# Query products, rows' moments and the last block's output products moved in a macaron layer kernel

### Which function is being tuned?

```python
def attention(hidden):                       # S0 = 0, vec0 = 0, 16 heads of 8
    ctrl = hidden @ W_ctrl + b_ctrl          # update gate, angles, candidate, q, k, v, alpha, beta, output gate
    def step(carry, x):
        vec, St = carry
        vec_new = u * rot(vec @ W_block, angle) + (1 - u) * c
        delta = vt - einsum('bhij,bhi->bhj', St, kt)
        S_new = at * St + bt * kt[..., :, None] * delta[..., None, :]
        read = einsum('bhij,bhi->bhj', S_new, qt)
        return (vec_new, S_new), (vec_new, read)
    m, vread = rmsnorm(reads, per head), rmsnorm(vec_states)
    return (concatenate([m, vread]) @ W_out + b_out) * sigmoid(og_in)

x = x + 0.5 * ffn(layernorm(x))              # router, top 2 of 8 experts, SwiGLU of width 512
x = x + attention(layernorm(x))
x = x + 0.5 * ffn(layernorm(x))
```

### Which lines change?

- In `between`, all blocks but the last: the multiplications of the query products (`query_terms`) come ahead of the wait for the read norms; their sums stay where they were.
- The moments of rows of block n - 1 are taken in `recurrence` of block n, ahead of its first read sum; before, those of blocks 0 to 2 were taken behind the last recurrence.
- Last block: the picks of the router's first half come ahead of the read norms; the squares of the first 96 steps' reads are taken ahead of those of the last 32; the product of the query norms no longer waits for the squares; the vector and bias products go into two free banks of `gate_up_ps`, ahead of the norms; the gated output, its sum into X and the moments go by halves, and the router's transposes of the last block wait half by half.
- All blocks: the memory is transposed half by half.

```diff
--- before.py
+++ after.py
@@ -390,6 +390,7 @@
         q_state_ready, addends_ready, decays_ready = sem("q_state_ready"), sem("addends_ready"), sem("decays_ready")
         reads_ready, reads_squared, reads_std, mem_ready, memT_ready = (
             sem(n) for n in ("reads_ready", "reads_squared", "reads_std", "mem_ready", "memT_ready"))
+        last_rows = sem("last_rows")
         vstd_ready, rv_ready, yv_ready, y_taken, weights_ready = (
             sem(n) for n in ("vstd_ready", "rv_ready", "yv_ready", "y_taken", "weights_ready"))
 
@@ -489,11 +490,13 @@
             def scores_of(u, phase, order):
                 for kind, n in order:
                     if kind == "T":
-                        if phase:
+                        if phase == 0:
+                            pe.wait_ge(x_in[n], 16)
+                        elif n + 1 < NB:
                             pe.wait_ge(att_free, n + 2)
-                        else:
-                            pe.wait_ge(x_in[n], 16)
                         for half in range(2):
+                            if phase and n + 1 == NB:
+                                pe.wait_ge(last_rows, half + 1)
                             pe.wait_ge(turn_free, u + 1)
                             for b in range(4):
                                 last = pe.transpose(turn[:, u % 2, b * P:(b + 1) * P], X[:, n * B + 4 * half + b, :],
@@ -676,6 +679,13 @@
                 u += 1
                 assert u == STAGE_USES + (n > 0)
 
+            def y_without_memory(n, half, to):
+
+                pe.wait_ge(yv_ready, 2 * n + half + 1)
+                pe.matmul(to, ident, yv[:, 4 * half:4 * half + 4, :].rearrange("p b d -> p (b d)"),
+                          start=True, stop=False)
+                pe.matmul(to, ones[0:1, :], over(lc[0:1, L_BOUT:L_BOUT + D], 1, 4), start=False, stop=False)
+
             def project(n, U):
 
                 u = 0
@@ -701,10 +711,17 @@
                     last.then_inc(turned, 1)
                     u += 1
 
-                pe.wait_ge(reads_squared, n + 1)
+                y_banks = [bank(U + 9 + half) for half in range(2)]
+                if n + 1 == NB:
+                    y_banks = [gate_up_ps[:, 2 + half, :] for half in range(2)]
+                    pe.wait_ge(states_kept, (len(PARTS) - 1) * (n + 1) + KEPT_CREDIT)
+                    for half in range(2):
+                        y_without_memory(n, half, y_banks[half])
+
                 pe.wait_ge(q_ss_ready, n + 1)
                 pe.wait_ge(turn_free, U + u + 1)
                 pe.matmul(bank(U + u)[:, 0:P], ident, q_ss[:, n % 2, :], start=True, stop=False)
+                pe.wait_ge(reads_squared, n + 1)
                 for j in range(HD):
                     last = pe.matmul(bank(U + u)[:, 0:P], reads_sq[:, j, :], ident, start=False, stop=(j == HD - 1))
                 last.then_inc(turned, 1)
@@ -720,8 +737,8 @@
                     last.then_inc(turned, 1)
                     u += 1
 
-                pe.wait_ge(mem_ready, 2 * (n + 1))
                 for half in range(2):
+                    pe.wait_ge(mem_ready, 2 * n + half + 1)
                     pe.wait_ge(turn_free, U + u + 1)
                     for k in range(4):
                         b = 4 * half + k
@@ -731,14 +748,12 @@
                     u += 1
 
                 for half in range(2):
-                    pe.wait_ge(yv_ready, 2 * n + half + 1)
                     pe.wait_ge(turn_free, U + u + 1)
-                    pe.matmul(bank(U + u), ident, yv[:, 4 * half:4 * half + 4, :].rearrange("p b d -> p (b d)"),
-                              start=True, stop=False)
-                    pe.matmul(bank(U + u), ones[0:1, :], over(lc[0:1, L_BOUT:L_BOUT + D], 1, 4), start=False, stop=False)
+                    if n + 1 < NB:
+                        y_without_memory(n, half, y_banks[half])
                     pe.wait_ge(memT_ready, 2 * n + half + 1)
                     for k in range(4):
-                        last = pe.matmul(bank(U + u)[:, k * D:(k + 1) * D], memT[:, 4 * half + k, :],
+                        last = pe.matmul(y_banks[half][:, k * D:(k + 1) * D], memT[:, 4 * half + k, :],
                                          mem_w[:, :], start=False, stop=(k == 3))
                     last.then_inc(turned, 1)
                     u += 1
@@ -1081,8 +1096,15 @@
             def memory_out(n, U, more):
                 u = 4
 
+                t0 = 0
+                if not more:
+                    root(0, 1)
+                    t0 = PARTS[3] * CK
+                    act.wait_ge(terms_used, READS * n + 3 * CK + 4)
+                    act.activation(reads_sq[:, :, 0:t0], reads[:, 0:t0].rearrange("p t j -> p j t"), ACT.Square)
                 act.wait_ge(reads_ready, n + 1)
-                act.activation(reads_sq, reads.rearrange("p t j -> p j t"), ACT.Square).then_inc(reads_squared, 1)
+                act.activation(reads_sq[:, :, t0:], reads[:, t0:].rearrange("p t j -> p j t"),
+                               ACT.Square).then_inc(reads_squared, 1)
                 act.wait_ge(turned, U + u + 1)
                 act.activation(read_norms[:, :], src(U + u, 0, 1), ACT.Sqrt, bias=eps_read,
                                scale=1.0 / HD).then_inc(reads_std, 1)
@@ -1090,8 +1112,6 @@
                 act.sem_inc(turn_free, 1)
                 if more:
                     place_values(n + 1)
-                else:
-                    root(0, 1)
                 u += 1
                 for half in range(2):
                     act.wait_ge(mem_ready, 2 * n + half + 1)
@@ -1270,7 +1290,6 @@
                     picks(0, 0)
                     rows_spreads(1, 0)
                 else:
-                    rows_moments(3, 1)
                     rows_spreads(1, 1)
                 dve.wait_ge(turn_free, u + RING_CREDIT)
                 picks(1, phase)
@@ -1507,7 +1526,7 @@
                                       ALU.mult)
                 link(dve.tensor_copy(kb_end[:, :, :, CK - 1], kb_c[:, :, CK - 1]))
 
-            def dots(a, outs, d0):
+            def dot_terms(a, outs, d0):
 
                 a_c, kb_c, at, made = by_step(a), by_step(kb), 0, []
                 flat = "p c r i -> p c (r i)"
@@ -1519,6 +1538,10 @@
                                              kb_c[:, :, 0:n_r, :].rearrange(flat), ALU.mult)
                     made.append((buf, outs[d - d0][:, :, d:]))
                 link(last)
+                return made
+
+            def dot_sums(made):
+
                 for buf, out_d in made:
                     last = dve.tensor_reduce(out_d, buf, AX.X, ALU.add)
                 link(last)
@@ -1528,18 +1551,25 @@
                 if n:
                     dve.wait_ge(states_kept, kept(n - 1, 4))
                 raw = [by_step(kk_raw[:, d, :]) for d in range(3)]
-                dots(k_t, raw, 1)
+                dot_sums(dot_terms(k_t, raw, 1))
                 for d in range(1, CK):
                     last = dve.tensor_tensor(by_step(kk[:, (d - 1) * P:d * P])[:, :, d:], raw[d - 1][:, :, d:],
                                              by_step(rk[:, d - 1, :])[:, :, d:], ALU.mult)
                 link(last)
 
-            def query_products(n):
+            def query_raw():
+                return [qk[:, :, 0::CK + 1]] + [by_step(qk_raw[:, d, :]) for d in range(3)]
+
+            def query_terms(n):
 
                 dve.wait_ge(qk_squared, n + 1)
+                return dot_terms(q_t, query_raw(), 0)
+
+            def query_products(n, made):
+
                 at_distance = [qk[:, :, CK * d::CK + 1] for d in range(CK)]
-                raw = [at_distance[0]] + [by_step(qk_raw[:, d, :]) for d in range(3)]
-                dots(q_t, raw, 0)
+                raw = query_raw()
+                dot_sums(made)
                 for d in range(1, CK):
                     last = dve.tensor_tensor(at_distance[d], raw[d][:, :, d:],
                                              by_step(decay[:, d - 1, 1:])[:, :, d:], ALU.mult)
@@ -1631,6 +1661,8 @@
                     if c == ANGLES_AT[n]:
                         angles(n + 1)
 
+                    if n and c == sum_at(n)[0]:
+                        rows_moments(n - 1, 1)
                     if c in sum_at(n):
                         sum_terms(n, sum_at(n).index(c))
 
@@ -1650,10 +1682,12 @@
                 dve.sem_inc(reads_ready, 1)
                 if more:
                     key_products(n + 1)
+                    query_dots = query_terms(n + 1)
 
                 else:
-                    rows_moments(0, 1)
-                    rows_moments(1, 1)
+                    rows_spreads(0, 1)
+                    dve.wait_ge(turn_free, HALF_DONE[1] + RING_CREDIT)
+                    picks(0, 1)
 
                 dve.wait_ge(reads_std, n + 1)
                 link(dve.reciprocal(read_norms[:, :], read_norms[:, :]))
@@ -1664,23 +1698,28 @@
```

(23 more changed lines are left out.)

### Where does the old version spend its time?

The page is one execution under the profiler, slowest core; times in us unless marked ns, Lnnn a source line. Parts: engine busy times, 40 slices in busy tenths (PEclk is TensorE's granted clock), DMA queues, the critical chain, the costliest instruction groups (busy, mean ns, idle before and its releaser), DMA issues.

```text
span 1104.5 us, 19431 instructions
## 1 busy us (share of the span) xinstructions
PE 834.5 (76%) x5216; PEld 685.5 (62%) x5217; DVE 808.9 (73%) x1944; ACT 479.9 (43%) x868; POOL 682.1 (62%) x789
## 2 busy tenths in 40 slices
PE   6169999999696976389846986550262689999993
PEld 6168999999543534244444445350242689999993
DVE  4675555556758999899898989898965755665565
ACT  2564444444357426524473546420115644444441
POOL 0307777766108985498959996798710067777752
PEclk9998999999896985659766986655555789999997
DMA  9201111112300000000000000000007011111135
GB/s 374 83 3 49 46 48 48 48 43 81 129 0 39 19 1 1 1 19 1 1 1 1 1 0 1 0 1 0 1 0 305 1 49 48 45 47 48 48 77 207
DMA packets 16216, 52.82 MB, mean 48 GB/s; under 512 B 5464, under 2 KB 5856, under 8 KB 15392
## 3 DMA queue, kind: packets, MB, share of 16 engines
q1 hardware_dynamic: 7072, 33.57, 8.0%
q0 software_dynamic: 9088, 18.63, 6.0%
HBM read 35.53 MB, written 16.65 MB: 47 GB/s over the span
## 4 chain that ended last, share of the span: by engine, by line
PE 46%; DVE 20%; POOL 20%; ACT 8%; issue 4%; DMA 0%; DVEq 0%; POOLq 0%; SPq 0%; ACTq 0%; PEldq 0%
PE gate_up_ps L569 23%; PE xt_eo_ps L579 12%; POOL arena L1825 4%; DVE arena L1582 3%; PE turn L630 3%; DVE gate_up_ps L1627 2%; ACT arena L808 2%; DVE arena L1621 2%; PE turn L527 2%; POOL arena L1875 2%; DVE arena L1608 2%; PE turn L508 2%; DVE xt_eo_ps L1618 2%; PE xt_eo_ps L556 1%; POOL arena L1828 1%
## 5 line engine op out<-in xcount | busy, mean ns | idle before, releaser
L569 PE MATMUL gate_up_ps<-arena 128*128 128x128 f32 x2272 | 280.0, 277 | 0.0
L569 PEld LDWEIGHTS gate_up_ps<-arena 128*128 128x128 f32 x2272 | 268.1, 194 | 0.0
L1764 POOL DMA_INDIRECT arena<-xn_dram,token_of x142 | 140.0, 986 | 147.8 <-DVE token_of L1341 103.5
L1780 POOL DMA_INDIRECT y_dram<-arena,dest_of x142 | 145.2, 1023 | 92.2 <-issue 51.5
L851 ACT ACTIVATE arena<-gate_up_ps 128x512 f32<-128x512 f32 x142 | 84.9, 598 | 167.7 <-PE gate_up_ps L569 167.7
L579 PE MATMUL xt_eo_ps<-arena 128*128 x1136 | 150.2, 275 | 1.3 <-DVE arena L1378 1.3
L579 PEld LDWEIGHTS xt_eo_ps<-arena 128*128 128x128 f32 x1136 | 138.2, 192 | 1.7 <-issue 1.7
L1369 DVE TENSOR_TENSOR arena<-arena,gate_up_ps 128x512 f32<-128x512 f32 x142 | 97.5, 687 | 53.2 <-ACT arena L851 32.4
L1385 DVE COPY arena<-arena 128x512 f32 x142 | 61.4, 432 | 78.2 <-issue 77.3
L857 ACT ACTIVATE arena<-arena 128x512 f32 x142 | 89.6, 631 | 58.0 <-PE gate_up_ps L569 56.6
L1912 POOL TENSOR_TENSOR arena<-states,arena 128x512 f32<-128x512 f32 x64 | 81.6, 1274 | 45.2 <-ACT arena L1119 34.9
(11 more groups left out here) (269 smaller groups left out, 1526.0 us busy)
## 6 DMA issues: line engine op xcount, KB each, us to landing
arena<-y_dram SPq DMA_DIRECT2D x16, 512.0 KB, 4.2
xn_dram<-arena SPq DMA_DIRECT2D x10, 512.0 KB, 3.2
arena<-gate_wt SPq DMA_DIRECT2D x2, 2048.0 KB, 10.4
arena<-up_wt SPq DMA_DIRECT2D x2, 2048.0 KB, 15.0
arena<-down_wt SPq DMA_DIRECT2D x2, 2048.0 KB, 20.1
arena<-xn_dram,token_of POOLq DMA_INDIRECT x142, 2.6
y_dram<-arena,dest_of POOLq DMA_INDIRECT x142, 2.3
X<-hidden SPq DMA_DIRECT2D x4, 512.0 KB, 6.2
```

The source lines that it names most:

```text
L569: last = pe.matmul(ps[:, k % 2, c * P:(c + 1) * P], weights[:, k % 2, c * P:(c + 1) * P], xsT[:, k % 2, :], start=True, stop=True)
L1764: pool.indirect_dma_start(out=rows[:, k, :], out_offset=None, in_=xn_dram, in_offset=bass.IndirectOffsetOnAxis(ap=token_of[:, j:j + 1], ax ...
L1780: pool.indirect_dma_start(out=y_dram, out_offset=bass.IndirectOffsetOnAxis(ap=dest_of[:, j:j + 1], axis=0), in_=eo[:, j % STORES, :], in_o ...
```

### How fast was the old version?

| | |
|---|---|
| time, median of 3 runs | 1107.68 us (1106.27 to 1108.98) |
| the profiled execution | 1106.35 us, span 1104.5 us |
| busy: PE, DVE, ACT, POOL | 834.5, 808.9, 479.9, 682.1 us |
| mean granted clock of TensorE | 0.831 |
| granted clock from 796 to 806, 806 to 816, 816 to 830 us | 0.50, 0.67, 0.50 |
| chain that ended last: PE, DVE, POOL, ACT | 46%, 20%, 20%, 8% |

### What did the forecast say?

GpSimd's rotation was taken to pace the middle blocks (0 gain) and a serial chain the last block's tail; 8 us of fixed products, 0.65 of memory turning and 1.0 of transposes, partly offset, gave scores 9 us earlier: 1098.7 us, range 1096.0 to 1101.5.

### Faster or slower?

The edit saved 0.95% of the run time.

| | before | after |
|---|---|---|
| time, median | 1108.33 us (1106.27 to 1110.41, 4 runs) | 1098.11 us (1094.35 to 1099.47, 4 runs) |
| ratio | | 0.9905, 95% interval 0.9882 to 0.9927 |
| profiled execution, span | 1106.35 us, 1104.5 us | 1097.92 us, 1096.1 us |
| busy: PE, DVE, ACT, POOL | 834.5, 808.9, 479.9, 682.1 us | 829.6, 812.5, 479.6, 682.4 us |
| mean granted clock | 0.831 | 0.836 |

A forecast was written before the change was run, and what follows sets the result against it.

The forecast's parts named there:

- the last block's tail: Serial chain behind the last recurrence, claimed to hold the whole gain: scores 9 us earlier.
- fixed products: Last block's vector and bias products on TensorE, moved ahead into banks of their own: 8 us leave the chain.
- norms' part: Last block's squares by parts and early query norm product: up to 2 us saved, eaten by the queue, booked 0.
- the third: Last block, from the start of the first memory product to the last row in X: 3.2 us off.
- The output rows by halves: Last block, VectorE takes output rows by halves; only the last four transposes remain of 1.98 us, saving 1.0.
- The middle blocks: Moments of 2.3 us fit VectorE's 3.15 us wait for GpSimd; earlier query products buy nothing; booked 0.
- The strongest case for slower: Moments stretch GpSimd's rotation, three blocks by 2.3 us each, and the tail's gain cancels: about 1114 us, slower 0.03.

The follow-up runs named there:

- moving VectorE's work alone: Kernel before, with only the moments of blocks 0 to 2, the picks and ScalarE's `root(0, 1)` moved earlier: 1108.20 us, ratio 0.9995.
- the whole change but its norms' part: Changed kernel, with the query norms' product and all the squares put back behind the last read sum: 1098.04 us, ratio 0.9911.
- the norms' part alone: Kernel before, with only the query norms' product ahead of the squares' wait and the first 96 steps' squares taken early: 1102.69 us, ratio 0.9961.

### Why was the prediction right, and where its reasons were off?

**The outcome.** The forecast was 1098.7 us with a range of 1096.0 to 1101.5; the kernel went from 1108.33 to 1098.11 us, ratio 0.9905 (0.9882 to 0.9927). The forecast put all of the gain into the last block's tail, at 9 us. Measured from VectorE's product on `rv`, its last small step behind the last recurrence, to the router's first score product, that tail went from 34.9 to 24.9 us in the traces. TensorE's work in it is, in this order: the norm product (the sum of the squared reads), the turned memory, and for each half of the sequences two fixed products (vector rows and bias, which need nothing of the memory) and a memory product.

**The main cause.** In the kernel before, TensorE's serial chain behind the last recurrence ran mostly at its half clock (granted clock 0.50 from 800 to 812 us and 0.62 from 812 to 826 us), and between the turned memory and the output it held four fixed products of 2.0 us each, 8 us in all, and then memory products of 2.0 us a half. The change takes the fixed products out of that chain and takes VectorE's picks out of the way of what follows. Moving the fixed products alone shortened the tail by 5.0 us (ratio 0.9944), moving VectorE's work alone gave no time (0.9995), and the whole change but its norms' part gave the whole gain (0.9911, tail 24.9 us). The fixed products' move is one way to this gain and not the only one: the whole change without it has the gain too (1097.04 us), at a higher clock. That the clock made the chain as dear as it was is shown by the old kernel with nothing but 17 unneeded products in TensorE's idle time: the same fixed products took 1.1 us each and the kernel 1099.10 us, ratio 0.9924.

**The sum, step by step.** Up to the end of the norm product the forecast booked nothing, and 0.05 us more was measured: the queue of fixed products put its start 0.5 us later against the mark, and the clock, which rose within it, made it 0.5 us shorter. From there to the start of the first memory product the forecast took off 4.05 + 0.65 = 4.7 us; it was 4.6 us (8.29 to 3.71). From there to the last row in X it took off 3.2 us (9.7 to 6.5); it was 4.3 us (9.72 to 5.42), and 0.9 us of this is the memory product, which the forecast left at 2.01 us and which took 1.14 us at the full clock. Behind that it took off 1.0 us; it was 1.2 us (2.80 to 1.58). So all steps but the third fell within 0.2 us of the forecast, and most of the third's surplus came from the clock, for which the forecast has no term. The two profiled spans differ by 8.4 us only, as they differ by 1.7 us the other way outside the tail; that the medians differ by 10.2 us, nearer to the forecast, is in part luck, since ahead of and behind the tail profiles of these kernels differ by up to 3 and 7 us.

**The fixed products were sized for one clock only.** The forecast booked 8 us for them as if that were their cost. It is their cost at 1.2 GHz. In the changed kernel with only the fixed products put back into the chain, TensorE ran there at a granted clock of 0.99 and they took 4.1 us together. The second half's pair ran while VectorE was busy with the first half, so only 2.1 us were lost behind the read norms, and 1.7 us were won ahead of them because nothing queued ahead of the norm product. The kernel took 1097.04 us, no more than the changed kernel. So the move is worth 6 us in the old kernel (1101.21 against 1107.63 us) and nothing in the new one: its price hangs on what else the kernel does. The forecast's total held because the changed kernel ran its fixed products at the half clock too, out of the chain. The granted clock is the first number to read for a term that is a TensorE duration. The Trainium skill ("TensorE: Matmul & The Clock Gate", Part 1) has the array at 1.2 GHz when it has been idle and at 2.4 GHz after sustained work; the old kernel with TensorE's idle time filled agrees, with 1.80 us for the norm product behind 5.85 us of filling work against 3.43 us without it; the changed kernel's own fixed products fit it less well, as the last section tells.

**VectorE as the next limit was left out.** The forecast did not name the earlier picks as part of the gain. With the fixed products moved alone, the picks ended at 825.0 us, 2.5 us after TensorE was done, and both gated outputs stood behind them. Their move is worth nothing while TensorE's chain is long (0.9995) and up to 5 us of tail once it is short (29.9 us with the fixed products moved alone, 24.9 us with the rest of the change; the halves and a granted clock of 0.87 against 0.74 count in that too).

**The norms' part: booked at 0, and 0 in place.** The forecast said that the queue of fixed products would eat what the earlier squares save. Undone in the changed kernel, it changed nothing (1098.04 us, tail 24.9 us). In the old kernel, with no such queue, it was worth 1.8 us of tail in the profiled execution and 5.3 us in the median (1102.69 against 1108.03 us, ratio 0.9961); where the other 3.5 us come from was not seen.

**The output rows by halves: forecast to save 1.0 us of transposes, and they save nothing.** VectorE takes the first half's moments between the two halves' sums. The forecast counted them, at 1.2 + 0.6 us, though its own rows give (6.6 + 2.6) / 8 = 1.15 us; they took 1.3 us. What it did not weigh is that with memory products of 1.1 us a half a whole sum comes sooner: with the sum taken whole and its moments behind it the last row was in X 4.0 us after the memory products began, against 5.4 us by halves, and the tail was 24.0 us, 0.9 us shorter. The time, 1099.25 us (ratio 0.9927, overlapping), shows no difference.

**The middle blocks: booked at 0, as far as can be seen.** The forecast put the moments (2.3 us) into 3.15 us in which VectorE waits for GpSimd, and held the query products' earlier start for worthless. With VectorE's work moved alone the wait fell to 0.81 us, so the moments fitted and cost nothing. In the changed kernel it was 3.77 us with the moments ahead of it, and 1.19 us with the query products put back: that is the slack they give, and it bought nothing. The last recurrence ended 2.5 us later than before in the profiles (800.68 against 798.21 us), but the kernels that leave the middle blocks alone show it at 798.08, 800.39 and 800.95 us, and those with all of the change's part there at 798.58, 798.59, 799.00 and 800.68 us. What lengthens a block by about 1 us is a meeting of two engines, told below, and it is found with and without the change. The strongest case for slower, GpSimd's rotation stretched by VectorE's moments, did not come: from its first product to its late one at line 1880 (1919 after) the rotation took 66.88 us in block 2 before and 66.81 us after.

**What stays open.** With only the query products put back the kernel took 1101.53 us, ratio 0.9943. Of the 3.6 us by which its profiled span exceeds the changed kernel's, 1.3 us are in the tail, whose clock rose later, and 2.8 us lie behind it, where three writes of the experts' rows (5.6 to 6.6 us each) stood in the chain; whether the edit brings either is not shown. The norms' part alone spread over 11 us from execution to execution (1098.54 to 1109.97), and one profile does not show how much of that was the clock. Every tail named here is of one execution. Why the clock rose sooner in one kernel than in another with the same products is not shown either.

### What carries over to other kernels?

Read the granted clock of the very stretch before you book a TensorE duration: the same product cost 2.0 or 1.1 us here, and 17 products that nobody needed, put where TensorE idled ahead of a serial tail, brought the time to 0.9924 of what it was by themselves. The stretch behind the tail took 267.6 to 274.5 us in the ten profiles, so compare the stretch that an edit touches and not only the whole time. Gains of single moves in such a tail don't add up; they take turns at being the limit (of the tail 5 us by the one move alone, no time by the other alone, 10 us by the whole), so test a move both alone on the old kernel and undone in the new one. Splitting work into halves can lose (5.4 against 4.0 us here) where other work stands between the halves on the engine that releases the second.

### What did the hardware show that was not expected?

**Two engines meeting.** In blocks 1 and 2 of the changed kernel a product of VectorE that takes 0.29 us took 1.38. Timeline of block 2:

```profile
683.93 1.26 POOL L1951 TENSOR_TENSOR arena<-states,arena 128x512 f32<-128x512 f32 x1 [3.55 <-DVE arena L1612]
683.96 1.38 DVE L1476 TENSOR_TENSOR decay<-decay 128x127 f32<-128x127 f32 x1
```

GpSimd started 0.03 us ahead, and VectorE's product ended at 685.34, just behind GpSimd's 685.19. With the query products put back the product on `rv` was the one that met GpSimd (1.18 us instead of 0.17). The change is not the cause of such meetings. In the old kernel with the norms' part alone, whose middle blocks are untouched, block 1 shows the same one:

```profile
570.09 1.27 POOL L1918 TENSOR_TENSOR arena<-states,arena 128x512 f32<-128x512 f32 x1
570.20 1.18 DVE L1601 TENSOR_TENSOR rv<-rv,vec_ss 128x8 f32<-128x8 f32 x1
```

In the profile of the kernel before neither product was drawn out in blocks 1 and 2, and these blocks took 115.6 and 115.9 us; in the changed kernel, with a meeting in each, they took 116.8 and 116.7 us. The Trainium skill ("SBUF — State Buffer", the section on the two separate sides) has an exclusive lock there: a VectorE op with two SBUF inputs and a GpSimd op that reads SBUF share a port pair, the one that starts first holds it for its whole instruction, and the other waits. The rows agree in order and length: VectorE's product started second each time and ended within 0.15 us of GpSimd's end, with about 1.0 to 1.1 us as the price here.

**A busy engine at the half clock.** In the changed kernel TensorE worked without a gap from 803.13 to 811.19 us on the fixed products, and each took 2.0 us to the end; the clock rose only within the norm product behind them (2.94 us against 3.43). Eight us of work in a row thus did not bring the full clock for the products in it. With the idle time filled by 128-column products from 800.53 us on, the query norms' product at 808.02 us already took 0.49 us instead of 0.80.
